# Mixer output reordered around a ScalarE root, and expert borders whose buffer releases skip GpSimd

## What was changed

Mixer output: VectorE's order in iteration b becomes rows(b), slot_rows(b-2), variance(b), gate_y(b+1), refine(b), one_hot(b-1). ScalarE makes the first guess of the inverse root (`root`: Ln, then Exp with scale -0.5), and one Newton step follows. TensorE's `counts` goes behind `project`. Experts: `rows_free` is gone, VectorE waits on the DMA's own semaphore, and in the last step the output of expert 13 comes earlier. The low parts of Wz and Wh are made in the recurrent block; their raw values lie in that block's tile `H`. Some semaphores of the mixer's preparation are merged (left out below).

```diff
@@ mixer output, ScalarE
+            def root(b):
+                act.wait_ge(var_ready, b + 1)
+                act.activation(sm[:, 8, :], sm[:, 2, :], ACT.Ln).then_inc(root_ready, 1)
+                act.wait_ge(root_ready, 2 * b + 1)
+                act.activation(sm[:, 9, :], sm[:, 8, :], ACT.Exp, scale=-0.5).then_inc(root_ready, 1)
-            norm(0)
-            for b in range(1, B):
-                columns(b - 1)
-                exps(b - 1)
+            for b in range(B):
+                root(b)
                 norm(b)
-            columns(B - 1)
+                if b:
+                    exps(b - 1)
+                columns(b)
             exps(B - 1)
@@ TensorE
             for b in range(B):
+                if b + 1 < B:
+                    project(b + 1)
                 if b:
                     counts(b - 1)
-                if b + 1 < B:
-                    project(b + 1)
                 transpose_x(b)
@@ VectorE, constants3
+                gate_y(0)
                 dve.wait_ge(w_landed, 32)
@@ rows: each half's bn_stats directly behind its add
-                for j in range(HF):
-                    c.step(nc.vector.bn_stats(st[:, j, :], r[:, j, 0:D]))
-                dve.wait_ge(rows_ready, b + 1)
-                for j in range(HF, N):
-                    c.step(nc.vector.bn_stats(st[:, j, :], r[:, j, 0:D]))
-            def stats(b, c):
+                    for j in range(HF * h, HF * h + HF):
+                        c.step(nc.vector.bn_stats(st[:, j, :], r[:, j, 0:D]))
+            def variance(b, c):
...
-                c.link(nc.vector.tensor_scalar(rstd.bitcast(I32), var.bitcast(I32), -0.5, 1597463007.0, ALU.mult, ALU.add))
-                for _ in range(3):
-                    c.link(nc.vector.tensor_tensor(t2, rstd, rstd, ALU.mult))
-                    c.link(nc.vector.scalar_tensor_tensor(t2, t2, -0.5, var, ALU.mult, ALU.mult))
-                    c.link(nc.vector.scalar_tensor_tensor(rstd, t2, 1.5, rstd, ALU.add, ALU.mult))
+            def refine(b, c):
+                dve.wait_ge(root_ready, 2 * b + 2)
+                c.link(nc.vector.tensor_tensor(t2, y0, y0, ALU.mult))
+                c.link(nc.vector.scalar_tensor_tensor(t2, t2, -0.5, var, ALU.mult, ALU.mult))
+                c.link(nc.vector.scalar_tensor_tensor(rstd, t2, 1.5, y0, ALU.add, ALU.mult))
...
-            gate_y(0)
             for b in range(B):
                 rows(b, c)
-                stats(b, c)
+                if b >= 2:
+                    slot_rows(b - 2, c)
+                variance(b, c)
+                if b + 1 < B:
+                    gate_y(b + 1)
+                refine(b, c)
                 if b:
                     one_hot(b - 1, c)
-                if b + 1 < B:
-                    gate_y(b + 1)
-                if b:
-                    slot_rows(b - 1, c)
+            slot_rows(B - 2, c)
             one_hot(B - 1, c)
             slot_rows(B - 1, c)
@@ experts
-                    if j == 1 and exists(e - 1):
-                        release(e - 1, 1 - par)        # GpSimd: waits for sent, counts rows_free up
...
-                    if k == 2 and exists(e - 2):
+                    if k == (1 if last_step(e) else 2) and exists(e - 2):
                         transpose_out(e - 2, par)
...
-            def add(e, par):
+            def add(e, par, again=True):
                 dve.wait_ge(o_ps, e + 1)
-                dve.wait_ge(rows_free, e + 1)
+                if again:
+                    dve.wait_ge(sent[par], 8 * SC * (e - par))
...
+                if last_step(e):
+                    add(e - 2, par)
                 low_hidden(e, par, 2)
...
             if ahead:
-                ahead.split_low(dve)
+                ahead.split_low(dve, range(3))
@@ recurrent block, VectorE
+            weights.split_low(dve, [3])
             norm_stats(0, 0)
...
                 low_x(0, 0, m)
+            weights.split_low(dve, [4])
             low_in(1, 1)
+            dve.wait_ge(weights.low, 5)
```

More of the change, by code:

```diff
@@ L334, in build_mixer_out @@
         ZT, XN, XNT = sb("zt", [P, L]), sb("xn", [P, N, D]), sb("xnt", [P, L])
-        st, sm = sb("st", [P, N, 6]), sb("sm", [P, 8, N])
+        st, sm = sb("st", [P, N, 6]), sb("sm", [P, 12, N])
         lg = sb("lg", [P, 3, N, NE])
@@ L340, in build_mixer_out @@
         pL, pC = (p[:, 0:N * NE].rearrange("p (j e) -> p j e", e=NE) for p in (pL, pC))
[L341 to L344, removed]
+        (w_landed, filled, parts_ready, z_ps, z_ready, o_ps, rows_ready, chain, var_ready, root_ready, nm_ready, xn_ready, xt_ps, xt_ready,
+         lg_ps, expin, exped, onehot, count_ps, slots_ready, sent, stored) = (sem(x) for x in (
+             "w_landed filled parts_ready z_ps z_ready o_ps rows_ready chain var_ready root_ready nm_ready xn_ready xt_ps xt_ready "
+             "lg_ps expin exped onehot count_ps slots_ready sent stored").split())
         u_landed = [sem("u_landed0"), sem("u_landed1")]
@@ L531, in rows @@
                         last.then_inc(rows_ready, 1)
+                        dve.wait_ge(rows_ready, b + 1)
                     else:
-                        c.step(last)
-                c.wait()
-                for j in range(HF):
-                    c.step(nc.vector.bn_stats(st[:, j, :], r[:, j, 0:D]))
-                dve.wait_ge(rows_ready, b + 1)
-                for j in range(HF, N):
-                    c.step(nc.vector.bn_stats(st[:, j, :], r[:, j, 0:D]))
-            def stats(b, c):
+                        c.link(last)
+                    for j in range(HF * h, HF * h + HF):
+                        c.step(nc.vector.bn_stats(st[:, j, :], r[:, j, 0:D]))
+            def variance(b, c):
                 total, gap, var = sm[:, 0, :], sm[:, 1, :], sm[:, 2, :]
-                if b:
-                    dve.wait_ge(xn_ready, 2 * b)
                 c.wait()
@@ L551, in stats @@
                 c.link(nc.vector.scalar_tensor_tensor(gap, gap, 0.25, gap, ALU.mult, ALU.mult))
-                c.link(nc.vector.scalar_tensor_tensor(var, var, 1.0 / D, gap, ALU.mult, ALU.add))
-                rstd, t2 = rows_of(b)[:, :, C_RSTD], sm[:, 4, :]
-                c.link(nc.vector.tensor_scalar(rstd.bitcast(I32), var.bitcast(I32), -0.5, 1597463007.0, ALU.mult, ALU.add))
-                for _ in range(3):
-                    c.link(nc.vector.tensor_tensor(t2, rstd, rstd, ALU.mult))
-                    c.link(nc.vector.scalar_tensor_tensor(t2, t2, -0.5, var, ALU.mult, ALU.mult))
-                    c.link(nc.vector.scalar_tensor_tensor(rstd, t2, 1.5, rstd, ALU.add, ALU.mult))
+                nc.vector.scalar_tensor_tensor(var, var, 1.0 / D, gap, ALU.mult, ALU.add).then_inc(var_ready, 1)
+            def refine(b, c):
+                total, var, t2, y0 = sm[:, 0, :], sm[:, 2, :], sm[:, 4, :], sm[:, 9, :]
+                rstd = rows_of(b)[:, :, C_RSTD]
+                dve.wait_ge(root_ready, 2 * b + 2)
+                c.link(nc.vector.tensor_tensor(t2, y0, y0, ALU.mult))
+                c.link(nc.vector.scalar_tensor_tensor(t2, t2, -0.5, var, ALU.mult, ALU.mult))
+                c.link(nc.vector.scalar_tensor_tensor(rstd, t2, 1.5, y0, ALU.add, ALU.mult))
+                if b:
+                    dve.wait_ge(xn_ready, 2 * b)
                 nc.vector.scalar_tensor_tensor(sm[:, 3, :], total, -0.5, rstd, ALU.mult, ALU.mult).then_inc(nm_ready, 1)
@@ L576, in slot_rows @@
             def slot_rows(b, c):
-                gate, at, over = sm[:, 7, :], sm[:, 0, :], sm[:, 1, :]
+                gate, at, over = sm[:, 7, :], sm[:, 10, :], sm[:, 11, :]
                 dve.wait_ge(exped, b + 1)
@@ L678, in build_mixer @@
             zeroed, consts_in, w_landed = sem1("zeroed"), sem1("consts_in"), sem1("w_landed")
-            cols_ps, cols_ready, fl_ps, fl_ready = (sem1(n) for n in ("cols_ps", "cols_ready", "fl_ps", "fl_ready"))
+            prep_ps, cols_ready, fl_ps, fl_ready = (sem1(n) for n in ("prep_ps", "cols_ready", "fl_ps", "fl_ready"))
             fl_chain, fl_arg, frow_ready = (sem1(n) for n in ("fl_chain", "fl_arg", "frow_ready"))
             u_landed = [sem1("u_landed0"), sem1("u_landed1")]
-            wt_ps, weigh_chain, diag_ready, row_ps, w3_ready, parts_ready, edge_ready, rows_ps = (sem1(n) for n in (
-                "wt_ps", "weigh_chain", "diag_ready", "row_ps", "w3_ready", "parts_ready", "edge_ready", "rows_ps"))
+            weigh_chain, diag_ready, w3_ready, parts_ready, edge_ready = (sem1(n) for n in (
+                "weigh_chain", "diag_ready", "w3_ready", "parts_ready", "edge_ready"))
+            COLS_PS, WEIGHTS_PS, ROW_PS, EDGES_PS = 1, 2, 3, 4
             n_chain, xn_ready, xnt_ps, xhi_ready, xlo_ready = (sem1(n) for n in (
@@ L789, in _ @@
                 pe.wait_ge(consts_in, 16 * N_VEC_DMAS)
-                pe.transpose(pT[:, 0:N_VEC], vecs, ident[0:N_VEC, 0:N_VEC]).then_inc(cols_ps, 1)
+                pe.transpose(pT[:, 0:N_VEC], vecs, ident[0:N_VEC, 0:N_VEC]).then_inc(prep_ps, 1)
```

(60 more changed lines are left out.)

## The computation

```python
x = u
x = x + long_conv_mixer(layernorm(x))       # ends in  out @ w_out + b_out
x = x + moe(layernorm(x))                   # 16 experts, capacity 512 rows each
x = x + min_gru(layernorm(x))               # W1, W2 up, Wz, Wh gates, scan, Wo down
x = x + moe(layernorm(x))

def moe(x):
    score = softmax(x @ Wg + bg)
    gate, idx = max(score), argmax(score)
    onehot = one_hot(idx)
    pos = sum((cumsum(onehot, axis=0) - 1) * onehot)
    keep = pos < cap                        # later rows get 0
    buf = scatter(x, idx, pos)              # (16, 512, 128)
    y = relu(buf @ W1 + b1) @ W2 + b2
    return where(keep, y[idx, pos] * gate, 0)
```

## The kernel as it stood

| | us |
|---|---|
| median of 3 runs (range) | 1270.73 (1268.32 to 1271.68) |
| profiled execution, its own time | 1269.19 |
| its span in the trace | 1267.4 |
| busy PE / DVE / ACT / POOL in the span | 1047.2 / 920.6 / 633.7 / 378.5 |

### Its profile

The page is one execution under the profiler, slowest core; times in us unless marked ns, Lnnn a source line. Parts: engine busy times, 40 slices in busy tenths (PEclk is TensorE's granted clock), DMA queues, the critical chain, the costliest instruction groups (busy, mean ns, idle before and its releaser), DMA issues. The chain is left out here.

```text
span 1267.4 us, 21805 instructions
## 1 busy us (share of the span) xinstructions
PE 1047.2 (83%) x6798; PEld 859.4 (68%) x6798; DVE 920.6 (73%) x2681; ACT 633.7 (50%) x1127; POOL 378.5 (30%) x341
## 2 busy tenths in 40 slices
PE   3999976664664499909999999999999999729994
PEld 2878865663653377707888888888888888517773
DVE  6665365546776499946678888888888887748994
ACT  2434310002232499926555555555555555209994
POOL 0000000000556156740113322333322223322777
PEclk9999987666775699958999999999999999859998
DMA  5439929966231433420001110001011000044321
GB/s 128 102 94 174 150 45 198 197 110 202 70 93 43 169 103 111 164 68 18 17 1 34 34 32 24 23 23 30 28 28 30 29 19 21 23 139 135 101 84 49
DMA packets 121714, 99.62 MB, mean 79 GB/s; under 512 B 8536, under 2 KB 108744, under 8 KB 121666
## 3 DMA queue, kind: packets, MB, share of 16 engines
q1 hardware_dynamic: 112348, 85.96, 27.9%
q0 software_dynamic: 8192, 11.90, 3.0%
q10 hardware_dynamic: 1126, 1.16, 0.3%
HBM read 69.68 MB, written 34.47 MB: 82 GB/s over the span
## 5 line engine op out<-in xcount | busy, mean ns | idle before, releaser
L1587 POOL TENSOR_TENSOR b_sf<-b_h,b_sk 128x512 f32<-128x512 f32 x64 | 88.0, 1375 | 350.6 <-DVE b_h L1822 350.6
L1114 PE MATMUL pY<-VG,toep 128*128 128x64 f16 (+4 forms) x1920 | 69.7, 203 | 41.8 <-DVE VG L1099 36.7
L1613 PE MATMUL b_pH<-b_xih,b_Wh_high 128*128 128x512 f32 x256 | 103.5, 404 | 0.0
L1392 DVE TENSOR_TENSOR e_htl<-e_hf,e_hth 128x512 fp32r<-128x512 f32 x128 | 86.2, 689 | 20.6 <-ACT e_hth L1341 20.3
L1613 PE MATMUL b_pZ<-b_xih,b_Wz_high 128*128 128x512 f32 x256 | 99.9, 390 | 0.0
L1613 PE MATMUL b_pH<-b_xih,b_Wh_low 128*128 128x512 f32 x256 | 99.9, 390 | 0.0
L1613 PE MATMUL b_pZ<-b_xih,b_Wz_low 128*128 128x512 f32 x256 | 99.8, 390 | 0.0
L1613 PE MATMUL b_pH<-b_xil,b_Wh_high 128*128 128x512 f32 x256 | 99.7, 389 | 0.0
L1613 PE MATMUL b_pZ<-b_xil,b_Wz_high 128*128 128x512 f32 x256 | 99.6, 389 | 0.0
L1114 PEld LDWEIGHTS pY<-VG,toep 128*128 128x128 f16 x1920 | 68.2, 110 | 43.6 <-DVE VG L1099 26.8
L1340 ACT ACTIVATE e_hf<-e_pH,cols 128x512 f32<-128x512 f32 x128 | 93.1, 728 | 5.9 <-PE e_pH L1270 5.7
(11 more groups left out here) (303 smaller groups left out, 2862.7 us busy)
## 6 DMA issues: line engine op xcount, KB each, us to landing
toep<-filt_rows SPq DMA_DIRECT2D x16, 1408.0 KB, 19.7
slots<-empty SPq DMA_DIRECT2D x8, 1056.0 KB, 14.1
w1f<-in_L_ffn_W SPq DMA_DIRECT2D x32, 256.0 KB, 3.0
w2f<-in_L_ffn_W SPq DMA_DIRECT2D x32, 256.0 KB, 2.9
e_rows<-slots SPq DMA_DIRECT2D x2, 3696.0 KB, 14.2
U<-in_L_attn_a_u SPq DMA_DIRECT2D x8, 512.0 KB, 4.2
o_rows<-in_L_attn_a_u SPq DMA_DIRECT2D x8, 512.0 KB, 5.0
x<-o_rows SPq DMA_DIRECT2D x8, 512.0 KB, 3.3
```

The lines of the kernel that those rows point to most:

```text
L1114: last = pe.matmul(pY[r][:, c, B * d:], toep[:, r, c, k, x0 - P * d:x0 - P * d + P], VG[:, r, v, c, 0:B * (TB - d)], start=d == 0 and (k, ...
L1392: nc.vector.tensor_tensor(HT[1][:, par, k, :], HF[:, k, :], f32(HT[0][:, par, k, :]), ALU.subtract).then_inc(h_low, 1)
L1587: pool.tensor_tensor(SF[:, m, :], H[:, par, m, :], SK[:, par, m, :], ALU.add).then_inc(s_done, 1)
L1613: last = pe.matmul(dst, w[i], x[j], start=start and n == 0, stop=stop and n == len(PARTS) - 1)
```

## Forecast, written ahead of the run

VectorE's mixer-output batch was to fall from 13.54 to near 10.0 us, leaving GpSimd's scatters (10.2 us a batch) as the next bound; 18 + 3 + 1 = 22 us saved gave 1249 us, range 1241 to 1261.

## On the chip

New time over old: 0.9826, so faster.

The changed kernel takes 1250.14 us (median of 4 runs, 1247.19 to 1250.3) against 1271.2 us before (4 runs, 1268.32 to 1274.54): ratio 0.9826, 95% interval 0.9804 to 0.9848. Its profiled execution took 1250.11 us with a span of 1248.1 us.

A forecast was written before the change was run, and what follows sets the result against it.

The forecast's parts named there:

- the border behind the first experts: First expert border: moving VectorE's split of Wz, beside which GpSimd's scatters took 3.10 instead of 0.97 us, saves about 3 us.
- the last border: Border at the end of the last expert block: the change gives at most 1 us.
- the main term: Mixer output: the last scatter ends at 399 to 403 instead of 419.8 us, taken as 18 us saved.
- vanished waits for the projection: Mixer output, each batch: VectorE's waits of 0.79 and 1.37 us for the projection go, 2.16 us.
- fewer operations per batch: Mixer output, inverse root on VectorE: three of ten operations stay, so some 1.4 of 2.02 us go.
- The table loads: Mixer output, ScalarE: if Ln and Exp do not stay loaded together, two 1.28 us loads a batch, about 1260 us.
- hidden behind gate_y: Mixer output: ScalarE's two small operations should hide behind VectorE's gate_y, 1.26 us in the timeline.
- late logits: Mixer output: with the loads and logits late at a low TensorE clock, period 14 us, time 1275 us.
- GpSimd as the next limit: Mixer output: 64 scatters need about 81.5 us, 10.2 us a batch, from slots near 317, ending at 399 to 403.
- The splits of Wz and Wh: Split of Wz moves from the first expert border to where VectorE idles 2.53 us for the recurrent input.

## Looking back

### Why the prediction was right in the sum, and where its terms were not

**Main cause.** The kernel went from 1271.2 to 1250.14 us because the mixer output went from 136.88 to 117.33 us, a gain of 19.55 us where the whole span shrank by 19.3 (the stretch ahead of it was 0.85 us longer, all else together 0.6 us shorter). That block is shorter because VectorE's batch fell from 13.54 to 10.40 us. There it meets GpSimd, whose eight scatters a batch, 0.97 us each and 0.30 us apart, need 10.2 us, and whose last scatter ends the block. The prediction took 18 us for this block, and this term held.

**The sum.** The prediction added 18 us for the mixer output, 3 for the border behind the first experts and 1 for the last border: 22 us, against 21.1 measured between the medians. The borders gave about 0.6 us instead of 4. The mixer output gave 1.5 us more than its 18, and 1.8 us of the 21.1 is that the two traced executions differ by less than the medians. So the mechanism was right for the main term, but that the total came within 1 us is in part luck.

**Order and root.** The prediction added 2.16 us of vanished waits for the projection and 1.4 us of fewer operations per batch. The waits did vanish, but for 1.6 us in all where 20.0 us had been. The parts aren't independent. With the new order and the Newton steps kept on VectorE a batch took 11.27 us and the block 121.56 us, so the order alone gives 2.27 us a batch and 15.3 us in all. With the root on ScalarE in the old order the block took 136.74 us, so the root alone gives 0.1 us: VectorE then waits 2.25 us for it. The root is worth 4.2 us, 0.87 us a batch (the saved operations less the 0.60 us that VectorE still waits), only when gate_y stands in front of its result. Two small parts of the change, the earlier first gate_y and the statistics directly behind each addition, were in both of these kernels and were not measured by themselves.

**The table loads.** The prediction wanted ScalarE's two operations (Ln and Exp) hidden behind gate_y. It named two table loads per batch as the danger, about 1260 us with the loads alone and 1275 us with late logits besides. The loads came, 16 of them at 1283 ns, and the kernel still took 1250 us, so that price was wrong. One load of each pair ran while ScalarE waited for the variance, and gate_y's 1.28 us hid most of the other. VectorE waits 0.60 us a batch for the root, where the prediction had nothing. That is the term which was missing: the batch is 10.40 us and not 10.0, and 0.2 us of the 0.60 is made up elsewhere in the batch, which no run took apart. The Trainium skill, page "ScalarE: Activation LUTs", section "Table sets: the hidden batching unit", says that Ln followed by Exp needs one load, as one set holds both. This trace shows two loads per batch, so the measurement decides against counting on it here. The load's 1283 ns agrees with what the section "What ACT_TABLE_LOAD costs" of that page states for the load alone.

**GpSimd as the next limit.** The prediction said 81.5 us of scatters behind first slots at 317 us, with the end at 399 to 403. Measured were first slots at 317.8, the scatters one behind the other, and the end at 401.1. With four of each batch's eight scatters left out the block became 10.5 us shorter while VectorE's batch stayed at 10.40 us; the four scatters of the last batch alone would give 5.1. So GpSimd ends the block, about 5 us later than VectorE's last slots would need. VectorE is not far behind as a limit: through the middle of the block GpSimd starts each batch at VectorE's 10.40 us and not at its own 10.2.

**The borders, the mis-sized term.** The prediction took 3 us for the first border, because one of GpSimd's scatters there took 3.10 instead of 0.97 us beside VectorE's split of Wz, and up to 1 us for the last. The blocks give 0.33 and 0.13 us. (The splits of Wz and Wh cost nothing in their new place, as forecast: the recurrent block takes 572.17 us, before 572.31.) With the borders changed and the mixer output left as before, the first expert block was 1.1 to 1.6 us shorter than before, yet the whole kernel, with its VectorE code moved out of the trap told of below, stayed at ratio 0.9999 (0.9987 to 1.001). Two things in the trace stand against the 3 us. The first is seen in the timeline of GpSimd in the changed kernel:

```profile
516.80 1.26 POOL L1266 DMA_INDIRECT x<-e_o,e_token  x1 [1.39 <-DVE e_o L1412]
...
530.43 2.26 POOL L1266 DMA_INDIRECT x<-e_o,e_token  x1 [0.30 <-issue]
...
538.10 0.97 POOL L1266 DMA_INDIRECT x<-e_o,e_token  x1 [0.30 <-issue]
```

The splits of W1, W2 and Wo stayed where they were (VectorE, 530.0 to 531.9 us), and one scatter still took 2.26 us beside them, where before two took 3.10 and 1.90 beside the splits of Wz and Wh. The chain of the last 16 scatters shrank from 23.8 to 22.3 us, not by 3. The second: the chain began 114.1 us into the block instead of 113.0. VectorE's output for expert 12, which starts the chain, waited 1.82 us for the landing of expert 10's scatters:

```profile
514.82 0.17 DVE L1409 COPY e_token<-e_rows 128x4 int32<-128x4 int32 x1 [1.82 <-DMA x<-e_o,e_token]
...
518.55 0.17 DVE L1409 COPY e_token<-e_rows 128x4 int32<-128x4 int32 x1 [1.33 <-DMA x<-e_o,e_token]
...
525.40 0.17 DVE L1409 COPY e_token<-e_rows 128x4 int32<-128x4 int32 x1 [3.84 <-PE e_pO L1311]
```

The wait at 518.55 is the output of expert 13, which the change had moved ahead. It held VectorE back from the low parts that TensorE needed, and TensorE stood still for 3.40 us:

```profile
521.01 0.74 PE L1280 MATMUL e_pY<-e_hth,e_w2h 128*128 128x512 f32 x1 [3.40 <-DVE e_w2l L1398]
521.54 0.63 PE L1280 MATMUL e_pY<-e_htl,e_w2h 128*128 128x512 f32 x1
...
524.52 0.40 PE L1280 MATMUL e_pY<-e_hth,e_w2l 128*128 128x512 f32 x1
```

TensorE's stop did not reach the end, as GpSimd still had scatters to work off. It is no accident, though: in all seven kernels with the new border code TensorE stands still at this place, for 2.7 to 3.7 us, where it was 0.17 us before. In the second expert block the last 16 scatters form one chain before and after, and start equally late (113.1 us into the block), so the shorter way to a free buffer gave nothing there.

How much of these small differences is chance can be seen from the seven kernels with the new border code. Their chains start 112.9 to 114.4 us into the first expert block and last 21.2 to 23.3 us, and one scatter beside the same splits takes 2.26 or 2.27 us in four of them and 1.95, 1.17 and 1.06 us in the others. The block takes 136.4 to 138.8 us, 137.6 on average, against 138.4 in the one trace of before; the second expert block takes 134.8 to 137.5 against 135.3. So by these averages the first border is worth about 1 us at most, and the last nothing that shows. The later start of the chain is within this spread, and what causes it stays open.

**What the prediction did not see at all.** The change could have lost 14 us of its gain elsewhere. With only the borders changed the kernel was 10 us slower than before (1282.01 us), because the recurrent block took 586.14 instead of 572.31 us: VectorE stood still for 2.8 to 2.9 us at each jump back to the start of its loop. The border code adds 33 instructions to VectorE's stream ahead of the recurrent loop, which then begins at instruction 1194 instead of 1161. The root on ScalarE takes 56 away, and the changed kernel has it at 1138. Putting 56 idle instructions back into the changed kernel, far ahead of the loop, made the recurrent block 586.87 us and the kernel 1261.74 us; moving the borders-only kernel on by 76, to 1270, brought it back to 571.86 us and 1268.45 us. So the changed kernel takes 1250 us and not about 1262, which lies outside the predicted 1241 to 1261, because the two changes offset each other in code length. Neither the change nor the prediction had planned for that: this part is luck. The kernel before was free of the effect, so it is no source of the gain. It did decide what each part is worth by itself: the new order without the root measured 1269.88 us, only 0.15% faster than before, although its mixer output was 15.3 us shorter.

### What to carry to other kernels

Read from the stage which wait ends last, shorten it until the next engine's serial work is the limit, and count that work first: here 64 scatters at 1.27 us gave the end to within 2 us. A slow hand-over to another engine is cheap only behind independent work as long as itself; put that work in first and then move the operation. When a part of a change behaves badly in a block that it does not touch, cut the span into blocks and look at the issue time at the loop's turn and at the packets of the instruction queues before you look for a cause in the data flow.

### What the runs showed of the hardware

The recurrent block holds a loop of 308 VectorE instructions. With the same work the block took 572 us in five kernels and 586 to 588 us in three. Two of the three have a partner that differs in the loop's place in the instruction stream alone. It began at 1138, 1161 and 1270 in the undisturbed kernels and at 1194 (twice) and 1201 in the disturbed ones. Each of the five jumps back to the loop's start then cost 2.75 to 3.1 us of VectorE ahead of the first operation of the turn, 14.6 us in all in the run with the moved code, against 0.28 to 0.34 us and 1.4 to 1.6 us in undisturbed kernels; and 25 to 26 more packets of 8 KB came in on one instruction queue (q14), 49 against 23 or 24. The Trainium skill, page "Runtime: NRT & Kernel Launch", section "Instruction fetch mechanics", says that an engine holds two pages of instructions, fetched in sequence, and that a taken branch to a place outside them stalls on a fetch. The stop at the jump back and the extra packets agree with that. The page puts a page at 256 instructions; the five places fit such pages for some offset of the stream, but they fit steps of 128 as well, and no run here separates the two.

In the changed mixer output TensorE's granted clock was 0.66 between 340 and 360 us, with TensorE busy for 18.31 of 20 us, against 0.70 and 12.45 us before; between 320 and 380 us it was 0.70 against 0.77. The waits for it vanished by order, not by a faster clock.
